# One program for attention and experts: weights split during attention, the first 52 tiles run among the last pair's routing

**Profiler page.** The page is one execution under the profiler, slowest core; times in us unless marked ns, Lnnn a source line. Parts: engine busy times, 40 slices in busy tenths (PEclk is TensorE's granted clock), DMA queues, the critical chain, the costliest instruction groups (busy, mean ns, idle before and its releaser), DMA issues. The chain is left out here.

```text
span 1743.1 us, 45360 instructions
## 1 busy us (share of the span) xinstructions
PE 1635.6 (94%) x13933; PEld 1551.9 (89%) x13934; DVE 1272.7 (73%) x3287; ACT 1218.7 (70%) x3602; POOL 768.5 (44%) x857
## 2 busy tenths in 40 slices
PE   5999999999999999999999999998159999999995
PEld 5899999999999999999999999897159999999995
DVE  5677777777777777777777777765557777777774
ACT  4777777777777777777777777775267777777773
POOL 3234444443433444444434434433415555555555
PEclk9999999999999999999999999999569999999998
DMA  6011111111111111111111111100445555555554
GB/s 203 25 44 43 37 37 37 52 58 37 37 37 48 54 45 37 37 37 49 61 37 37 37 44 54 48 25 25 152 129 86 87 87 86 86 88 89 86 86 49
DMA packets 93261, 105.69 MB, mean 61 GB/s; under 512 B 9424, under 2 KB 86128, under 8 KB 93104
## 3 DMA queue, kind: packets, MB, share of 16 engines
q1 hardware_dynamic: 62032, 63.29, 13.1%
q0 software_dynamic: 26672, 36.27, 12.5%
q10 hardware_dynamic: 4528, 5.77, 1.1%
HBM read 58.22 MB, written 47.07 MB: 60 GB/s over the span
## 5 line engine op out<-in xcount | busy, mean ns | idle before, releaser
L400 POOL TENSOR_TENSOR prob<-prob,inv 128x512 f32<-128x512 f32 x256 | 266.7, 1042 | 674.2 <-DVE inv L558 673.5
L471 ACT ACTIVATE prob<-bank_s,low 128x128 f32<-128x128 f32 x1024 | 362.0, 366 | 162.8 <-DVE low L553 159.7
L553 DVE TENSOR_REDUCE low<-bank_s 128x4 f32<-128x512 f32 x256 | 176.6, 690 | 254.2 <-PE bank_s L725 254.2
L1007 POOL DMA_INDIRECT out<-stage,number x142 | 232.4, 1637 | 54.8 <-issue 54.6
L471 ACT ACTIVATION_READ_ACCUMULATOR prob<-bank_s,low 128x1 f32 x1024 | 207.8, 203 | 0.0
L1056 ACT ACTIVATE hidt_h<-stage 128x512 fp32r<-128x512 f32 x142 | 89.8, 632 | 121.4 <-DVE stage L1153 119.8
L581 DVE TENSOR_TENSOR kt_l<-bank_a,kt_h 64x512 fp32r<-64x512 f32 x256 | 173.0, 676 | 1.8
L732 PE MATMUL bank_t<-ident,prob 128*128 128x128 f32 x1024 | 162.6, 282 | 11.0 <-POOL prob L400 11.0
L725 PE MATMUL bank_s<-kt_l,qt_h 128*128 128x256 f32 x512 | 166.0, 324 | 0.0
L464 ACT ACTIVATE probt<-bank_t 128x512 f32<-128x512 f32 x256 | 152.7, 597 | 16.2 <-PE bank_t L732 15.5
L497 ACT ACTIVATE ot_h<-bank_v 128x512 fp32r<-128x512 f32 x128 | 76.4, 597 | 123.4 <-PE bank_v L758 122.6
(11 more groups left out here) (195 smaller groups left out, 5621.8 us busy)
## 6 DMA issues: line engine op xcount, KB each, us to landing
stage<-lists SPq DMA_DIRECT2D x71, 265.0 KB, 2.8
xin<-in_x SPq DMA_DIRECT2D x32, 256.0 KB
xres<-in_x SPq DMA_DIRECT2D x32, 256.0 KB, 2.8
out<-x SPq DMA_DIRECT2D x32, 256.0 KB, 2.1
stage<-in_W ACTq DMA_DIRECT2D x11, 512.0 KB, 5.1
cin<-in_ctx SPq DMA_DIRECT2D x32, 128.0 KB
cin<-in_ctx SPq DMA_DIRECT2D x64, 64.0 KB
stage<-in_W SPq DMA_DIRECT2D x5, 512.0 KB, 7.6
```

Of the source, the lines that this page charges most:

```text
L400: pool.tensor_tensor(prob[:, n % 4, :, :], prob[:, n % 4, :, :], wide(inv[:, n % 4, :], P), ALU.mult).then_inc(s_norm.sem, 1)
L471: e = act.activation(prob[:, n % 4, h, :], bank_s[n % 2][:, h * P:(h + 1) * P], ACT.Exp, bias=low[:, n % 4, h:h + 1], scale=-1.0, accum_ou ...
L553: dve.tensor_reduce(low[:, n % 4, :], bank_s[n % 2][:, :].rearrange("p (h k) -> p h k", h=4), AX.X, ALU.min).then_inc(s_low.sem, 1)
L1007: pool.indirect_dma_start(out, bass.IndirectOffsetOnAxis(ap=number[:, u, b:b + 1], axis=0), ysum[:, u, b, :], None, compute_op=ALU.add).th ...
```

**Old kernel.**

- time, median of three: 1750.1 us
- the profiled execution: 1744.92 us, span 1743.1 us
- TensorE matmul busy: 1635.6 us (94%)
- VectorE busy: 1272.7 us (73%)
- ScalarE busy: 1218.7 us (70%)
- GpSimd busy: 768.5 us (44%)
- granted TensorE clock, mean: 0.973 of full speed
- HBM read, written: 58.22 MB, 47.07 MB

**Task.**

```python
def attention(x, context):                      # x (64, 128, 256), context (64, 128, 192)
    q, k, v = heads(x @ w_q), heads(context @ w_k), heads(context @ w_v)
    attn = softmax(einsum('bhid,bhjd->bhij', q, k) * 64 ** -0.5)
    return merge(einsum('bhij,bhjd->bhid', attn, v)) @ w_o + b_o

def experts(x):                                 # D 256, H 512, E 8, TOP_K 2
    raw_gate = softmax(x @ gate)
    mask = one_hot(top_k(raw_gate, 2)).sum(-2)
    gate_topk = mask * raw_gate / max((mask * raw_gate).sum(-1), 1e-12)
    h = relu(einsum('btd,edh->beth', x, W1) + b1)
    return einsum('bte,betd->btd', gate_topk, einsum('beth,ehd->betd', h, W2) + b2)

x = x + attention(layernorm(x), ctx)
x = x + experts(layernorm(x))
```

**Modification.** Both stages stand in one block. In each of the 32 pairs a quarter of one expert's weights (W1 and W2 laid out together by the host as `w12`, 32 quarters of 128 x 512) is loaded, split by ScalarE and GpSimd, and stored with both parts to `halves` in DRAM. The parts of an expert are loaded to its "home", 4,096 elements a partition, in SBUF that attention shares: that of expert 0 in the last pair, those of experts 1 to 7 one after another when attention has ended. The table is worked out twice: for 52 tiles of rows that the first 30 pairs are sure to have filled (full tiles only), during units 5 to 7 of the last pair; for the other 19 during tiles 6 to 11. The output projection of the last pair and the routing of the last two stand among the first tiles. Tiles are loaded from ScalarE's queue in place of SyncE's, three tiles ahead. Twelve tiles are written out in place of four; seven spare regions stand in place of one. The part of W1 that a tile uses is copied in one ScalarE instruction in place of two, and the buffer `hid` is doubled.

```diff
+    EARLY = ((PAIRS - 2) * TOP * TILE - E * (TILE - 1)) // TILE
+    LATE_TILES = TILES - EARLY
+    SPARES = E - 1
+    QUARTERS, QUARTER = 4, 512
+    HOME = QUARTERS * 2 * QUARTER
+    halves = nc.dram_tensor("halves", (E * QUARTERS, P, 2, QUARTER), F32, kind="Internal").ap()
...
             def iterations(engine, body):
...
                 body(PAIRS - 1)
-                body(PAIRS)
-                body(PAIRS + 1)
...
+            STATIC = 3 * STEPS
+            FIRST = EARLY // STEPS * STEPS - STEPS
+            def tiles(engine, body, second=None):
+                for j in range(0, STATIC, STEPS):
+                    body(j, STEPS)
+                with engine.Fori(STATIC // STEPS, FIRST // STEPS) as it:
+                    body(it * STEPS, STEPS)
+                engine.wait_ge(table, T_ALL)
+                if second is not None:
+                    second()
+                with engine.Fori(FIRST // STEPS, LOOPED // STEPS) as it:
+                    body(it * STEPS, STEPS)
+                body(LOOPED, TILES - LOOPED)
...
             def _(sp):                                  # SyncE, in each pair
                     if has(it, PREV):
                         wait(sp, a_done, it, "o1")
                         dst = out[...]
                         sp.dma_start(dst, x1[:, :, :]).then_inc(x1_out, 16)
                     if has(it, CUR):
                         sp.dma_start(xres[:, :, :], src).then_inc(r_in, 16)
+                        if not isinstance(it, int) or it > 0:
+                            store_quarter(it - 1)
+                        sp.dma_start(q_raw, w12[bass.ds(it, 1), :, :]...).then_inc(q_in, 16)
+                def store_quarter(n):
+                    sp.wait_ge(q_lo, n + 1)
+                    sp.dma_start(halves[bass.ds(n, 1), :, :, :]..., q_both).then_inc(q_out, 16)
...
+                wait(sp, a_full, PAIRS - 1, "v11")
+                sp.wait_ge(q_out, 16 * (PAIRS - 1))
+                load_home(0)
+                store_quarter(PAIRS - 1)
+                arrived(0)
                 body(PAIRS)
+                wait(sp, dve_step, PAIRS, "ln2")
                 sp.wait_ge(x1_out, 16 * (PAIRS + 1))
+                sp.dma_start(b2_all, ...).then_inc(bias_in[1], 16)
+                sp.wait_ge(q_out, 16 * PAIRS)
+                for e in range(1, E):
+                    load_home(e)
+                    arrived(e)
...
             def body(it):                               # GpSimd
+                        if n == 6 and has(it, CUR):
+                            pool.wait_ge(q_hi, it + 1)
+                            pool.tensor_tensor(q_both[:, QUARTER:].bitcast(F32R), q_raw, q_both[:, 0:QUARTER],
+                                               ALU.subtract).then_inc(q_lo, 1)
...
             def body(it):                               # ScalarE
+                        if n == 5 and has(it, CUR):
+                            act.wait_ge(q_in, (it + 1) * 16)
+                            if not isinstance(it, int) or it > 0:
+                                act.wait_ge(q_out, it * 16)
+                            act.activation(q_both[:, 0:QUARTER].bitcast(F32R), q_raw, ACT.Copy).then_inc(q_hi, 1)
...
+            def set_weights(j, u):
+                    e = act.value_load(weights_of[0:1, bass.ds(j, 1)], ...)
+                    loads = act.value_load(loads_of[0:1, bass.ds(j, 1)], min_val=1, max_val=E)
+                    act.wait_ge(at_home, loads)
+                    act.activation(wst[u % 2][:, :, :, :], homes[:, bass.ds(e, 2 * DC * H)]..., ACT.Copy)
+                    act.activation(bst[:, u % 2, :], b1t[...], ACT.Copy).then_inc(w_set, 1)
...
             def body(it):                               # VectorE
+                        if isinstance(it, int) and it == PAIRS - 1 and n >= 5:
+                            (early_counts, early_experts, early_rows)[n - 5]()
...
+                def needs_from(first, n, space):        # which adds a tile waits for
+                    step(dve.tensor_tensor(opens[:, 0:many], expert_of[:, own], expert_of[:, ahead_of_it], ALU.not_equal))
+                    step(dve.tensor_tensor(laps[:, 0:many], opens[:, 0:many], half_no[:, own], ALU.add))
+                    step(dve.tensor_scalar(need_of[:, own], laps[:, 0:many], 1.0, 32.0, ALU.max, ALU.mult))
...
+                        if isinstance(j, int) and 6 <= j < 12:
+                            (late_counts, late_left, late_places, late_experts, late_offsets, late_rows)[j - 6]()
...
+                pe.wait_ge(table, T_EARLY)               # TensorE, after the last pair's loop body
+                turn_x(0, 0)
+                product(PAIRS, "f0")
+                product(PAIRS, "o1")
+                turn_x(1, 1)
+                up(0, 0)
+                product(PAIRS, "y0")
+                def tile_body(j0, count):
+                    for u in range(count):
+                        j = j0 + u
+                        e = home_of(j)
+                        if present(j + 2):
+                            turn_x(j + 2, (u + 2) % STEPS)
+                        if isinstance(j, int) and j == 0:
+                            product(PAIRS, "y1")
+                        if present(j + 1):
+                            up(j + 1, (u + 1) % STEPS)
+                        down(j, u, e)
+                        if isinstance(j, int) and j == 0:
+                            product(PAIRS + 1, "l0")
+                        if isinstance(j, int) and j == 4:
+                            product(PAIRS + 1, "f0")
```

More of the change, by code:

```diff
@@ L156, in program @@
         SPARE = STEPS * 2 * ROW - 2 * UNIT
-        stage = keep("stage", [P, RAWS * UNIT + SPARE])
+        stage_room = keep("stage_room", [P, (1 + RAWS) * UNIT + SPARE])
+        stage = stage_room[:, UNIT:]
         pad = keep("pad", [P, 2, ROW])
[L161 to L169, removed]
+        pad_no = keep("pad_no", [P, SPARES * 2, ROW - D])
         const = sem("constants")
@@ L195, in program @@
[L195 to L203, removed]
+            WORK, HOMES = 10 * UNIT, E * HOME
@@ new lines, in program, with place @@
+            shared = ExitStack()
+            taken_to = [0]
+            def place(name, *shape, dt=F32):
+                first = taken_to[0]
+                taken_to[0] = first + int(np.prod(shape))
+                return at_place(name, [P, *shape], dt)
+            at_place = sb_in(shared)
+            wq = [place(f"wq_{s}", DC, INNER, dt=F32R) for s in "hl"]
+            wk = [place(f"wk_{s}", INNER, dt=F32R) for s in "hl"]
+            wv = [place(f"wv_{s}", INNER, dt=F32R) for s in "hl"]
@@ new lines, in program @@
+            wst = [place(f"wst_{k}", DC, 2, H, dt=F32R) for k in range(2)]
+            xst = [place(f"xst_{s}", 2, DC, TILE, dt=F32R) for s in "hl"]
+            hidt = [place("hidt_h", 2, HC, TILE, dt=F32R)]
+            with ExitStack() as raw:
+                hid = sb_in(raw)("hid", [P, 2, HC, TILE])
+            hidt.append(place("hidt_l", 2, HC, TILE, dt=F32R))
+            assert taken_to[0] == WORK
+            homes = sb("homes", [P, HOMES])
+            x1 = stage_room[:, 0:2 * D].rearrange("p (b d) -> p b d", b=2)
@@ new lines, in program @@
+            assert STATIC < FIRST < LOOPED < TILES and 0 < LATE_TILES <= EARLY
+            b1t = sb("b1t", [P, E * HC])
+            b2_all = stage_room[:, 0:E * D]
+            one = lambda name, *shape, dt=F32: sb(name, [1, *shape], dt)
+            count, tiles_f, full_f, ahead = one("count", E), one("tiles_f", E), one("full_f", E), one("ahead", E)
+            up_i, tiles_i, end_of = (one(name, E, dt=I32) for name in ("up_i", "tiles_i", "end_of"))
+            ahead_m, upto, jump = one("ahead_m", E, E), one("upto", E), one("jump", E)
@@ new lines, in program, with passing @@
+            begin = one("begin", E + 1)
+            left, early = one("left", E), one("early", E)
+            tile_no, half_no = one("tile_no", EARLY), one("half_no", 1 + (TILES + 1) // 2 * 2)
+            expert_of, weights_of, loads_of, row_of = (one(name, TILES, dt=I32) for name in (
+                "expert_of", "weights_of", "loads_of", "row_of"))
+            need_of = one("need_of", TILES, dt=I32)
+            def passing(space, n):
+                rest = [space[:, (E + k) * n:(E + k + 1) * n] for k in range(5)]
+                return space[:, 0:n * E].rearrange("p (j e) -> p j e", e=E), *rest
@@ new lines, in program, with in_stage @@
+            early_space = stage_more.rearrange("p n c -> p (n c)")[0:1, :]
+            late_space = yt.rearrange("p b c t -> p (b c t)")[0:1, :]
+            assert (E + 5) * EARLY <= 3 * UNIT and (E + 5) * LATE_TILES <= 2 * D and E * D == 2 * UNIT
+            def in_stage(first, *shape):
+                view = stage[:, first:first + int(np.prod(shape))]
+                names = "abc"[:len(shape)]
+                return view.rearrange(f"p ({' '.join(names)}) -> p {' '.join(names)}", **dict(zip(names, shape)))
```

(148 more changed lines are left out.)

628 lines of the change are left out of this document (295 added, 333 removed).

**After the run.** Faster: a run takes 2.9% less time than it did.

| | before | after |
|---|---|---|
| time, median | 1751.1 us of 4 runs | 1701.55 us of 4 runs (1697.25 to 1704.08) |
| ratio | | 0.9711, 95% interval 0.9683 to 0.9739 |
| the profiled execution | 1744.92 us, span 1743.1 us | 1704.08 us, span 1702.3 us |
| TensorE matmul busy | 1635.6 us (94%) | 1647.3 us (97%) |
| HBM read, written | 58.22, 47.07 MB | 75.00, 67.38 MB |

The page after, its slices: the trough at slices 29 and 30 is gone from PE, and a ridge of transfers stands in its place.

The account below looks back on a forecast made before the run. TensorE sets the pace in both stages but stands empty 62.3 us between them. Removing 65 us and giving back 24 us: 1750 - 65 + 24 = 1709 us, range 1684 to 1738 us; chance 0.87 of faster by over 0.5%.

Parts of the forecast that it names:

- Gap and clock: Between attention and the expert tiles: 65 us could go, 3 us of it from clock; 9 us of holes return at hand-over.
- Attention, +6 us: In attention: ScalarE copy and GpSimd subtraction per pair bound nothing; what slips into TensorE's queue costs 0.2 us a pair.
- Homes, 14 MB loaded while tiles run, +7 us: In the tiles: loading seven experts' homes among transfers filling half of DMA time makes scatter-adds land later, 7 us.
- Late table and second pass through the experts, +2 us: In late tiles: expert changes make an add wait for the one before, and late tables take VectorE time, 2 us.
- The end, not in the sum: After the last tile: the prediction's sum has no term and no size for this stretch.
- The way to slower that I named: In attention: a quarter's load queues behind three transfers, ScalarE holds up each pair 2.5 us; 80 us lost, 1765 us.

**Why the prediction was right, and where two of its terms were not.**

The forecast was 1709 us with 1684 to 1738 us as the range; the time is 1701.55 us. The main cause of the outcome is the one forecast: the stretch between attention and the first tile, where TensorE stood empty for 62.3 of 85 us at a clock down to 0.50, is all but closed. From the last score reduction of attention to VectorE's first result of tile 0 it took 82.0 us before and takes 22.1 us now.

Attention's length differs between executions that ought to be alike, so the sum is best read against one with the same length. The kernel before, with attention's tensors only moved in memory, has the time of the kernel before (ratio 0.9994, 0.9984 to 1.0003) and starts its last reduction at 1221.1 us, as the changed kernel does at 1221.2 us. Its span is 1756.6 us, that of the changed kernel 1702.3 us: 54.3 us less. The medians differ by 49.6 us. The two figures come from different occasions: beside the moved kernel the kernel before had a median of 1757.6 us, beside the changed kernel 1751.1 us.

- **Gap and clock, 65 us less 9 us of holes at the hand-over: 56 us.** The same stretch is 81.4 us there (1302.5 - 1221.1) and 22.1 us after, so 59.3 us. What the clock gave back, put at 3 us, is in it and was not measured by itself; the granted clock was 0.50 for most of the gap before and 0.67 to 0.86 from 1210 to 1240 us after. The holes came out at the size forecast, 8.7 us of TensorE time from 1210 to 1250 us, but partly by luck. I took them to come from the early tables on VectorE and the start of the first tile. In the trace 4.2 us are waits for GpSimd's normalisation of the last pair's scores, which the kernel before has too (4.1 us); 2.0 us are a routing copy behind the tables, and 0.6 us the first tile's rows. With the tiles held back until all routing was through, the stretch was 36.6 us and the time 1716.1 us: about three quarters of what was closed come from doing the split and the table early, one quarter from tiles among the routing.
- **Attention, +6 us: a step that failed.** I took 0.2 us a pair for ScalarE's copy and GpSimd's subtraction. No such cost is seen. From the first to the last score reduction, four kernels with all of the quarter work (load, copy, subtraction and store of a weight quarter in each pair) took 1187.6 to 1193.4 us: the changed kernel and three edits of its other parts. The two without any took 1189.1 us (the changed kernel with that work taken out) and 1190.2 us (the kernel before with its tensors moved). The trace of before suggested even +13.8 us, its last reduction at 1207.4 us against 1221.2 us. As far as the times tell, that was no effect of the change: its one profiled execution took 1744.92 us, under all timed runs of that kernel. Leaving out the copy, the subtraction or the transfers, one at a time, gained nothing clear of this spread (1185.4 to 1193.4 us).
- **Homes, 14 MB loaded while tiles run, +7 us: right.** Without these loads tile 0 to tile 70 took 434.1 us in place of 441.6 us, so 7.5 us, and the time was 1695.6 us. Against all the kernels that keep the loads, 438.5 to 441.6 us, it is 4.4 to 7.5 us. The mechanism was the one named: DMA share 0.95 and 0.87 from 1260 to 1340 us, adds that wait up to 7.2 us for those ahead to land (2.8 us without the loads), and also a tile that comes 3.1 us late. The loads are issued by SyncE and the tile loads by ScalarE; the Trainium skill ("DMA: Bandwidth & Descriptors", section "Issuing engines are not separate DMA queues") says that transfers started by different engines run on the same 16 DMA engines and interleave. This trace agrees with it, by those 3.1 us, which fell to 0.2 us when SyncE's loads were left out.
- **Late table and second pass through the experts, +2 us:** 3.7 us over the kernel before remain in the tiles when the home loads are out. How they divide between the late table, the routing and the last products among the tiles stays open.
- **The end, not in the sum: -5.9 us, the other step that failed.** I described the spare regions and gave them no time. Before, each spare tile at the end waited for the add ahead of it, as all wrote the same spare rows; three such waits of up to 2.3 us and what hangs on them made the end, from VectorE's first result of the last tile, 23.2 to 23.4 us. With seven spare regions it is 17.5 us, and with only that wait put back 22.3 us.

The terms as measured, -59.3 + 7.5 + 3.4 - 5.9 = -54.3 us (3.4 is what is left of 10.9 us in the tiles, against the kernel with its tensors moved), against -41 us forecast. The way to slower that I named, a quarter's load that holds up ScalarE for 2.5 us a pair, did not occur: the trace has no wait ahead of ScalarE's copy, and attention is as long with the loads as without them. Its 1765 us was also added up wrongly: 1750 - 65 + 80 leaves out the 24 us of the other terms, and with them it is 1789 us.

The smaller parts of the change (tile loads from ScalarE's queue, the doubled `hid`, the one copy of W1) were not tried by themselves. In the steady part of the tiles TensorE is full before and after: 100.00 of 100 us from 1400 us before, 40.00 of 40 us from 1340 us after.

**What to carry to other kernels.**

Where two stages are parted by set-up work, look first for what of the set-up can be done before the first stage ends: here the split, which needs only inputs, and a table from the counts of the first 30 pairs together closed 45 of 82 us, and interleaving the stages added 15 us. ScalarE, about three quarters busy, took 0.6 us of additional work every 37 us with no cost that could be told from the spread between executions. Before a difference between two traces is explained, set the profiled execution beside the timed runs of its own kernel, and keep one run that changes nothing that matters: the 13.8 us that seemed to be a cost of the change were in the kernel before as well.

**What the runs showed of the hardware.**

Attention took 1175.6 us from the first to the last reduction in the one profiled execution of the kernel before, and 1185 to 1193 us in all other traces, whatever was in them. In the middle of attention a pair took 36.92 us in that execution and 37.3 to 37.4 us in the others. Within a pair the difference lies in one place: the wait ahead of one reduction grows from 1.26 to about 2.05 us, though the records have the matmuls whose scores it reads as early as ever; 0.37 us of this come back ahead of the next pair's first reduction (3.50 against 3.13 us). ScalarE waits there too: its copy of the finished attention rows (`ot_h`), just ahead of this reduction, started 1.5 us after its matmuls began in the first of the two executions below (905.29 - 903.75) and 3.1 us after in the second (917.03 - 913.90). The first fence is the kernel before, the second the same kernel with its tensors moved, each in the middle of attention:

```profile
906.19 0.69 DVE L553 TENSOR_REDUCE low<-bank_s 128x4 f32<-128x512 f32 x1 [1.26 <-PE bank_s L725]
```

```profile
917.17 0.69 DVE L553 TENSOR_REDUCE low<-bank_s 128x4 f32<-128x512 f32 x1 [2.08 <-PE bank_s L725]
```

What makes that wait differ stays open; no run here isolates it, and no second trace of the unchanged kernel exists. It isn't the clock, which is 1.00 in this stretch of the profiled execution of before and of that after alike.
